# A convolution block of windowed attention and Fourier modes: the matrix products of a tick in another order, and V in 64x64 tiles

## The chip, the cores and the metric

The program runs on the 8 cores of one Trainium2 chip. Two cores share one of the four images. The metric is the device time in microseconds of the slowest core.

## The reference

Input `x` is (4, 512, 512, 64) in fp32. Layer 0 normalises the channels in groups of two over the image, cuts it into windows of 8x8 pixels, and runs attention inside each window (64 tokens, 4 heads of 16 channels); layer 1 normalises again and multiplies 32 x 17 Fourier modes by weights. Both are added to their input.

```python
x = x + attention(_gn(x), ...)      # layer 0
x = x + modes(_gn(x), ...)          # layer 1: rfftn, 32x17 modes, irfftn
...
x = x + modulator[None]                                   # one window: (64 tokens, 64 channels)
qkv = jnp.einsum('bnc,dc->bnd', x, w_qkv) + b_qkv
attn = jnp.einsum('bhnd,bhmd->bhnm', q, k)
attn = jax.nn.softmax(attn, axis=-1)
out = jnp.einsum('bhnm,bhmd->bhnd', attn, v)
out = jnp.einsum('bnc,dc->bnd', out, w_proj) + b_proj
```

## The kernel before

Four passes. `pass1` sums the image for the statistics, `pass2` does layer 0 and the width part of the Fourier transform, `pass3` the height part, the mode product and the way back, `pass4` the inverse width part and the output. Each core runs `pass2` over all 64 strips (8 rows of pixels) of its image and stores half of them.

A strip holds 32 pairs of windows. The two windows of a pair, a and b, lie in the partitions 0 to 63 and 64 to 127, one channel each. Four pairs make a tile, 8 tiles a strip, and one **tick** handles one tile per stage, so `pass2` is `for s in range(S + 3): for c in range(NC): tick(s, c)` on every engine, with `NC` = 8. Stages of different tiles overlap: in tick c, TensorE (PE) projects tile c, computes the scores of tile c-2, transposes tile c-3 and multiplies the values of tile c-4.

The path of a tile: `project_qk` and `project_v` (PE); `move_qk`, ScalarE (ACT), copies q and k from PSUM and adds a bias, `spread_v` (ACT, four copies) puts V by head into `v_diag`; `mask_k`, GpSimd (POOL), writes k per head; `scores` (PE); `less_maximum` of half 0 and half 1, VectorE (DVE), a reduction `peak` and a difference `shifted` each; `turn` (PE) transposes the differences through the identity; `exponentials` (ACT) writes `probs`; `values` (PE) multiplies by `v_diag` and then by `ones_diag` for the sums; `inverse_sums` (ACT, logarithm and exponential); `normalise` (DVE) writes `heads`. One to two strips later `project_out` (PE) makes one row of output per tick and `residual` (DVE) adds it to `xs`; `square` (ACT, every second tick) and `add_square`, `fold`, `add_modulator` (POOL) serve the statistics, the transform and the next strip. `width_transform` (PE, in ticks 2 and 6 of a strip) and `move_modes` (ACT) make the Fourier modes of a strip.

The order on each engine is written out by hand in its `tick`; each engine runs its own queue in order, and `wait_item` counts semaphores for the dependences between them. PSUM has eight banks: two for q, k, modes and output (`qk_banks`), four for scores (`score_banks`, of which `turn` overwrites the first two), one for values and sums, one for V.

The weights of V, `w_in[:, 2]`, are block diagonal over the windows a and b, so half of them is zero; `project_v` multiplies by all 128 x 128.

## Time and profile before

| | us |
|---|---|
| median of 3 timed runs | 2890.35 |
| lowest, highest | 2889.16, 3195.73 |
| the profiled execution, its own time | 2881.33 |
| its span on the slowest core | 2879.6 |
| spans of the 8 cores | 2869.8 to 2879.6 |

The page and the rows are of core 2, the slowest of the profiled execution. Its own time is 1.7 us more than the span; the median of the timed runs is 9.0 us more than its own time. The pass that the diff touches lies between about 240 and 2600 us of the span.

### The profile page before, as it was taken

How to read it: one execution, taken by the hardware profiler on the slowest of the kernel's cores; microseconds unless marked ns; L12 is line 12 of the kernel's file. 1: busy time of each engine (PE TensorE's matmuls, PEld its weight loads, DVE VectorE, ACT ScalarE, POOL GpSimd, SP SyncE). 2: the span in 40 equal slices, each digit the busy share in tenths (PEclk: the TensorE clock that was granted, in tenths of full speed). 3: DMA queues.
4: the chain of work that ended last, by engine and by line, in shares of the span. 5: the costliest groups of instructions: out<-in, count | busy, mean ns of one | idle time of the engine just before them, and what ended most of it. 6: DMA issues, size and time to landing. Idle time of an engine off the chain costs nothing. (4 is left out here: it accounts for less than half of the span.)

```text
span 2879.6 us, 138026 instructions; the slowest of 8 cores (2869.8 to 2879.6 us)
## 1 busy us (share of the span) xinstructions
PE 2741.9 (95%) x57838; PEld 1948.0 (68%) x57838; DVE 2015.3 (70%) x3383; ACT 2063.7 (72%) x5095; POOL 1556.8 (54%) x2058
## 2 busy tenths in 40 slices
PE   8888999999999999999999999999999999997995
PEld 1116777777777777777777777777777777775753
DVE  8995677777777777777777777777677777771254
ACT  5656788888888888878888877777778888871210
POOL 0004666666666666666666666666666666652000
PEclk9998999999999999999999999999999999996555
DMA  9993222222222222222223333333333233215699
GB/s 311 336 322 101 86 95 64 64 64 60 64 64 64 62 63 63 64 61 63 64 79 93 93 90 89 88 92 89 85 90 91 89 92 91 73 52 180 241 330 332
DMA packets 135802, 330.51 MB, mean 115 GB/s; under 512 B 33620, under 2 KB 34516, under 8 KB 118808
## 3 DMA queue, kind: packets, MB, share of 16 engines
q1 hardware_dynamic: 135192, 321.69, 35.2%
q8 instruction: 467, 7.65, 1.1%
q14 instruction: 143, 1.17, 0.2%
HBM read 254.26 MB, written 67.37 MB: 112 GB/s over the span
## 5 line engine op out<-in xcount | busy, mean ns | idle before, releaser
L792 DVE TENSOR_REDUCE peak<-score_banks 128x8 f32<-128x512 f32 x1024 | 701.8, 685 | 576.5 <-PE score_banks L587 576.5
L865 POOL TENSOR_SCALAR k_heads<-qk_sb,b_q,head_mask 128x256 f32<-128x256 f32 x1024 | 557.9, 555 | 604.6 <-ACT qk_sb L741 604.5
L796 DVE TENSOR_TENSOR shifted<-score_banks,peak 128x512 f32<-128x512 f32 x1024 | 708.0, 691 | 35.1
L741 ACT ACTIVATE qk_sb<-qk_banks,b_q 128x512 f32<-128x512 f32 x512 | 353.5, 691 | 411.7 <-PE qk_banks L558 387.4
L603 PE MATMUL score_banks<-ident,shifted 128*128 128x128 f32 x4096 | 561.5, 280 | 9.0 <-issue 5.1
L729 ACT ACTIVATE v_diag<-v_bank 64x128 f32<-64x128 f32 x2048 | 552.2, 270 | 18.3
L703 ACT ACTIVATE probs<-score_banks 128x512 f32<-128x512 f32 x1024 | 551.1, 595 | 9.9 <-PE score_banks L603 9.2
L603 PEld LDWEIGHTS score_banks<-ident,shifted 128*128 128x128 f32 x4096 | 439.3, 141 | 103.0 <-DVE shifted L796 69.6
L891 POOL TENSOR_TENSOR sum_sq<-sum_sq,sq 128x512 f32<-128x512 f32 x256 | 326.3, 1274 | 234.6 <-ACT sq L751 228.9
L900 POOL TENSOR_TENSOR shared<-shared,mod_cur 128x512 f32<-128x512 f32 x256 | 325.3, 1271 | 197.6 <-DVE w_qk L842 197.6
L587 PEld LDWEIGHTS score_banks<-k_heads,qk_sb 32*64 32x64 f32 x16384 | 238.9, 131 | 223.9 <-issue 212.9
L659 PE MATMUL qk_banks<-w_out,heads 128*128 128x128 f32 x2048 | 367.7, 303 | 6.2 <-DVE xs L828 6.2
L587 PE MATMUL score_banks<-k_heads,qk_sb 32*64 32x128 f32 x16384 | 360.6, 281 | 7.3 <-ACT probs L703 0.8
L879 POOL TENSOR_TENSOR folded<-xs 128x256 f32<-128x256 f32 x512 | 361.7, 728 | 5.9 <-DVE xs L828 5.9
L558 PE MATMUL qk_banks<-shared,w_qk 64*64 64x128 f32 x8192 | 350.0, 283 | 9.3 <-issue 9.2
L620 PE MATMUL value_bank<-probs,v_diag 128*32 128x64 f32 x16384 | 337.0, 222 | 3.2 <-issue 2.4
L659 PEld LDWEIGHTS qk_banks<-w_out,heads 128*128 128x128 f32 x2048 | 269.7, 192 | 95.7 <-issue 91.5
L570 PE MATMUL v_bank<-w_v,shared 128*128 128x128 f32 x2048 | 315.8, 277 | 9.1 <-ACT v_diag L729 5.1
L629 PE MATMUL value_bank<-probs,ones_diag 128*32 128x256 f32 x4096 | 317.2, 380 | 0.6 <-issue 0.6
L620 PEld LDWEIGHTS value_bank<-probs,v_diag 128*32 128x32 f32 x16384 | 253.4, 109 | 89.7 <-issue 89.3
L570 PEld LDWEIGHTS v_bank<-w_v,shared 128*128 128x128 f32 x2048 | 271.8, 193 | 12.2 <-issue 9.4
L558 PEld LDWEIGHTS qk_banks<-shared,w_qk 64*64 64x64 f32 x8192 | 221.8, 133 | 73.3 <-issue 11.7
(127 smaller groups left out, 2318.8 us busy)
## 6 DMA issues: line engine op xcount, KB each, us to landing
p_x<-in_x SPq DMA_DIRECT2D x64, 1024.0 KB, 7.7
shared<-in_x_t SPq DMA_DIRECT2D x256, 256.0 KB, 3.2
xs<-in_x SPq DMA_DIRECT2D x256, 256.0 KB, 3.0
x<-xs SPq DMA_DIRECT2D x112, 256.0 KB, 4.5
room<-in_w_mix SPq DMA_DIRECT2D x6, 2176.0 KB, 17.1
shared<-x SPq DMA_DIRECT2D x8, 1024.0 KB, 20.9
early_w<-x SPq DMA_DIRECT2D x8, 1024.0 KB, 18.7
room<-x SPq DMA_DIRECT2D x8, 1024.0 KB, 16.7
```

What stands on the lines that cost most here:

```text
L558: last = nc.tensor.matmul(qk_banks[to:to + 64, o:o + P], w_qk[rows, i, 64 * ab:64 * ab + 64], tok[rows, odd::2, :], start=True, stop=True)
L570: last = nc.tensor.matmul(v_bank[:, (2 + q) * P:(3 + q) * P], tok, w_v[:], start=True, stop=True)
L587: last = nc.tensor.matmul(score_banks[to:to + 64, o:o + P], qk_sb[rows, t % 4, odd, 0, twin, :], k_heads[rows, t % 4, odd, twin].rearrange ...
L603: last = nc.tensor.transpose(score_banks[:, o:o + P], shifted[:, t % 2, u, g, twin].rearrange("p h n -> p (h n)"), ident[:])
L620: nc.tensor.matmul(value_bank[o:o + 32, pair * N:pair * N + N], v_diag[:, t % NC, 2 * pair + g, ab].rearrange("p h k -> p (h k)"), probs[: ...
L659: last = nc.tensor.matmul(qk_banks[:, 512 * i + 3 * P:512 * i + 4 * P], tok, w_out[:], start=True, stop=True)
L703: nc.scalar.activation(probs[:, t % 2, u].rearrange("p w g a n -> p (w g a n)"), score_banks[:, 512 * u:512 * u + 512], ACT.Exp)\
L729: last = nc.scalar.activation(dst[:, :, odd, :, h, :], src[:, :, h], ACT.Copy)
L792: nc.vector.tensor_reduce(peak[:, t % 2, half], rows, axis=AX.X, op=ALU.max).then_inc(peak_ok, 1)
L796: nc.vector.tensor_tensor(shifted[:, t % 2, half].rearrange("p g w h n -> p g (w h) n"), rows, peak[:, t % 2, half].unsqueeze(3).to_broadc ...
L865: last = nc.gpsimd.tensor_scalar(k_heads[:, c % 4, :, :, h, :], qk_sb[:, c % 4, :, 1], b_q[:, 1:2], head_mask[:, h:h + 1], ALU.add, ALU.mult)
L879: last = nc.gpsimd.tensor_tensor(folded[:, eo, rows].rearrange("p r i c -> p (r i) c"), side(0), side(1), op)
```

## The change

On PE a tick now runs `scores`, `width_transform` (in ticks 2 and 6), `values`, `turn` in two halves, `project_out`, `project_v`, `project_qk`. V is made of 8 products of 64x64 with the 64 columns of each window's own weights, in place of 2 of 128x128. The results of q/k, V and output share the two `proj_banks`, each row half of the array with a bank of its own; the first half of the transposes has a bank of its own (`turn_bank`), the second goes into the first of the score banks, and the width modes into the last of them. The evacuation of tile c (`spread_v`, `move_qk`) and `mask_k` come in tick c+1, `normalise` one tick earlier. `project_out` waits for both evacuations of the tile before, `spread_v` for the residual, the residual for q/k. The exponentials and the transposes have a semaphore per half.

```diff
-        w_v = sb("w_v", [P, P])
+        w_v = sb("w_v", [P, C])
...
-        qk_banks, score_banks = bank("qk_banks", 2), bank("score_banks", 4)
-        value_bank, v_bank = bank("value_bank"), bank("v_bank")
+        proj_banks, score_banks = bank("proj_banks", 2), bank("score_banks", 4)
+        value_bank, turn_bank = bank("value_bank"), bank("turn_bank")
+        qk_out, v_out, heads_out = (proj_banks[:].rearrange("p (b n) -> p b n", b=2)[:, :, lo:hi]
+                                    for lo, hi in ((0, 2 * P), (2 * P, 3 * P), (3 * P, 4 * P)))
+        v_out = v_out.rearrange("p b (h u m) -> p b h u m", h=2, u=UN)
+        modes_out = score_banks[:, 3 * 512 + 2 * P:3 * 512 + 3 * P]
...
-                wait_item(pe, xt_sum, s, -1, NG, c // 2 + 1)
-                wait_item(pe, qk_ok, s, -1, NC, c)
...
-            def project_v(s, c):
-                if not live(s, -1, c):
-                    return
-                wait_item(pe, xt_sum, s, -1, NG, c // 2 + 1)
-                wait_item(pe, vd_ok, s, -1, NC, c)
-                for q in range(2):
-                    tok = xt[:, (s - 1) % XT, CH * c + 2 * q:CH * c + 2 * q + 2].rearrange("p w n -> p (w n)")
-                    last = nc.tensor.matmul(v_bank[:, (2 + q) * P:(3 + q) * P], tok, w_v[:], start=True, stop=True)
-                last.then_inc(v_ps, 1)
...
-                    for odd in range(2):
+                    for ab in range(2):
                         for half in range(2):
                             for g in range(2):
                                 rows = slice(64 * half + 32 * g, 64 * half + 32 * g + 32)
-                                to, o = 64 * (half ^ odd), 512 * (2 * half + g) + P * twin
+                                to, o = 64 * ab, 512 * (2 * half + g) + P * twin
...
-            def turn(s, t):
-                if not live(s, -1, t):
...
-                wait_item(pe, shift_ok, s, -1, 2 * NC, 2 * t + (3 if live(s, -1, t + 1) else 2))
-                for u in range(UN):
-                    wait_item(pe, probs_ok, s, -1, NU, UN * t + u - 1)
...
-                    last.then_inc(turn_ps, 1)
+            def width_transform(s, half):
+                if not live(s, -3):
...
+                if not live(s, -1, 4 * half):
+                    pe.wait_ge(shift_ok, 2 * NC * S)
...
+            def turn(s, t, u):
+                if not live(s, -1, t):
+                    return
+                if u == 0:
+                    wait_item(pe, probs_ok[0], s, -1, NC, t)
+                    wait_item(pe, shift_ok, s, -1, 2 * NC, 2 * t + 1)
+                else:
+                    wait_item(pe, shift_ok, s, -1, 2 * NC, 2 * t + (3 if live(s, -1, t + 1) else 2))
+                    wait_item(pe, probs_ok[1], s, -1, NC, t)
+                for twin in range(UP):
+                    for g in range(2):
+                        o = (2 * twin + g) * P
+                        last = nc.tensor.transpose((turn_bank, score_banks)[u][:, o:o + P],
+                                                   shifted[:, t % 2, u, g, twin].rearrange("p h n -> p (h n)"),
+                                                   ident[:])
+                last.then_inc(turn_ps[u], 1)
...
-                wait_item(pe, heads_ok, s, off, NC, NC)
-                wait_item(pe, x1_ok, s, off, PS, r)
                 if live(s, -1, c - 1):
                     wait_item(pe, qk_ok, s, -1, NC, c)
+                    wait_item(pe, vd_ok, s, -1, NC, c)
+                wait_item(pe, x1_ok, s, off, PS, r)
+                wait_item(pe, heads_ok, s, off, NC, NC)
...
+            def project_v(s, c):
+                if not live(s, -1, c):
...
+                wait_item(pe, qk_ok, s, -1, NC, c)
+                wait_item(pe, vd_ok, s, -1, NC, c)
+                wait_item(pe, xt_sum, s, -1, NG, c // 2 + 1)
+                for pair in range(CH):
+                    to = 64 * (pair % 2)
+                    for ab in range(2):
+                        rows = slice(64 * ab, 64 * ab + 64)
+                        nc.tensor.matmul(v_out[to:to + 64, ab, :, pair // 2], xt[rows, (s - 1) % XT, CH * c + pair, :],
+                                         w_v[rows, :], start=True, stop=True)
+            def project_qk(s, c):
+                if not live(s, -1, c):
+                    return
+                tok = xt[:, (s - 1) % XT, CH * c:CH * (c + 1), :]
+                for i in range(2):
+                    for odd in range(2):
+                        for ab in range(2):
+                            rows, to = slice(64 * ab, 64 * ab + 64), 64 * (ab ^ odd)
+                            last = nc.tensor.matmul(qk_out[to:to + 64, ab, P * i:P * i + P], w_qk[rows, i, 64 * ab:64 * ab + 64],
+                                                    tok[rows, odd::2, :], start=True, stop=True)
+                last.then_inc(qk_ps, 1)
             def tick(s, c):
                 scores(s, c - 2)
-                if c in (3, 7) and live(s, -3):
-                    wait_item(pe, y_ok, s, -3, 2, c // 4 + 1)
+                if c in (2, 6):
+                    width_transform(s, c // 4)
+                values(s, c - 4)
+                turn(s, c - 3, 0)
+                turn(s, c - 3, 1)
                 project_out(s, c)
                 project_v(s, c)
                 project_qk(s, c)
-                if c in (2, 6):
-                    width_transform(s, c // 4)
-                turn(s, c - 3)
-                values(s, c - 4)
...
+            def spread_v(s, t):
...
+                off, r = ended(t % NC)
+                strip = s if t >= 0 else s - 1
+                wait_item(act, qk_ps, s, -1, NC, t + 1)
+                if live(strip, off):
+                    wait_item(act, x1_ok, strip, off, PS, r + 1)
+                wait_item(act, value_ps, s, -1, NC, t - 7)
+                for odd in range(2):
+                    for h in range(2):
+                        src = v_out[64 * odd:64 * odd + 64, :, h].rearrange("p b u (g k) -> p b (u g) k", k=HD)
+                        dst = v_diag[64 * h:64 * h + 64, t % NC, :, odd].rearrange("p b u g h k -> p b (u g) h k")
+                        last = nc.scalar.activation(dst[:, :, :, h, :], src, ACT.Copy)
+                last.then_inc(vd_ok, 1)
...
+            def move_qk(s, t):
...
+                wait_item(act, qk_ps, s, -1, NC, t + 1)
...
+            def exponentials(s, t, u):
...
+                wait_item(act, turn_ps[u], s, -1, NC, t + 1)
+                wait_item(act, value_ps, s, -1, NC, t - 1)
+                nc.scalar.activation(probs[:, t % 2, u].rearrange("p w g a n -> p (w g a n)"),
+                                     score_banks[:, 0:512] if u else turn_bank[:], ACT.Exp).then_inc(probs_ok[u], 1)
...
             def tick(s, c):
-                move_qk(s, c)
+                spread_v(s, c - 1)
                 if c in (2, 6):
                     move_modes(s, c // 4)
-                exponentials(s, c - 3)
-                spread_v(s, c)
+                move_qk(s, c - 1)
                 inverse_sums(s, c - 4)
+                exponentials(s, c - 3, 1)
+                exponentials(s, c - 3, 0)
                 if c % 2 == 1:
                     square(s, c)
...
+            def less_maximum(s, c, half):
+                t = c - 2
                 if not live(s, -1, t):
                     return
+                if half == 1 and c in (2, 6) and live(s, -3):
+                    wait_item(dve, y_ok, s, -3, 2, c // 4 + 1)
                 wait_item(dve, score_ps, s, -1, NC, t + 1)
                 rows = score_banks[:, 1024 * half:1024 * half + 1024].rearrange("p (g a n) -> p g a n", g=2, n=N)[:, :, 0:CH]
                 nc.vector.tensor_reduce(peak[:, t % 2, half], rows, axis=AX.X, op=ALU.max).then_inc(peak_ok, 1)
                 wait_item(dve, peak_ok, s, -1, 2 * NC, 2 * t + half + 1)
-                wait_item(dve, turn_ps, s, -1, NU, UN * (t - 1))
+                wait_item(dve, turn_ps[half], s, -1, NC, t - 1)
...
+                if live(s, -1, c):
+                    wait_item(dve, qk_ps, s, -1, NC, c + 1)
                 wait_item(dve, out_ps, s, off, PS, r + 1)
-                if live(s, -1, c):
-                    wait_item(dve, qk_ok, s, -1, NC, c + 1)
-                if c in (2, 6) and live(s, -3):
-                    wait_item(dve, y_ok, s, -3, 2, c // 4 + 1)
                 slot = (s + off) % RING
                 if r == 0:
                     dve.wait_ge(loaded[slot], ((s + off) // RING + 1) * 16 * NG)
                 row = xs[:, slot, r].rearrange("p i a c -> p i (a c)")
-                nc.vector.tensor_tensor(row, halves(3 * P, 4 * P), row, ALU.add)\
+                nc.vector.tensor_tensor(row, heads_out, row, ALU.add)\
                     .then_inc(x1_ok, 1)
             def tick(s, c):
-                less_maximum(s, c - 2, 0)
-                normalise(s, c - 5)
-                less_maximum(s, c - 2, 1)
+                less_maximum(s, c, 0)
+                less_maximum(s, c, 1)
+                normalise(s, c - 4)
                 residual(s, c)
...
-                mask_k(s, c)
+                mask_k(s, c - 1)
```

The order on PE, one plain tick from its scores on. Before:

```order
L587 MATMUL score_banks<-k_heads,qk_sb 64x128 x16
L659 MATMUL qk_banks<-w_out,heads 128x128 x2
L570 MATMUL v_bank<-w_v,shared 128x128 x2
L558 MATMUL qk_banks<-shared,w_qk 64x128 x8
L603 MATMUL score_banks<-ident,shifted 128x128 x8
L620 MATMUL value_bank<-probs,v_diag 32x64 x16
L629 MATMUL value_bank<-probs,ones_diag 32x256 x4
L587 MATMUL score_banks<-k_heads,qk_sb 64x128 x16
```

After:

```order
L561 MATMUL score_banks<-k_heads,qk_sb 64x128 x16
L596 MATMUL value_bank<-probs,v_diag 32x64 x16
L605 MATMUL value_bank<-probs,ones_diag 32x256 x4
L622 MATMUL turn_bank<-ident,shifted 128x128 x4
L622 MATMUL score_banks<-ident,shifted 128x128 x4
L639 MATMUL proj_banks<-w_out,heads 128x128 x2
L653 MATMUL proj_banks<-w_v,shared 64x2x32 x8
L665 MATMUL proj_banks<-shared,w_qk 64x128 x8
```

The eight transposes of L603 stood between q/k and the values; as L622 they stand in two groups of four behind the sums, next to the output of L639. V (L570) was two products of 128x128 behind the output, and is eight (L653) ahead of q/k.

The order on ACT, a tick with a square. Before:

```order
L741 ACTIVATE qk_sb<-qk_banks,b_q 128x512
L703 ACTIVATE probs<-score_banks 128x512 x2
L729 ACTIVATE v_diag<-v_bank 64x2x4x16 x4
L714 ACTIVATE log_sum<-value_bank 128x256
L717 ACTIVATE inv_sum<-log_sum 128x256
L751 ACTIVATE sq<-xs 128x512
L741 ACTIVATE qk_sb<-qk_banks,b_q 128x512
```

After:

```order
L714 ACTIVATE v_diag<-proj_banks 64x2x4x16 x4
L724 ACTIVATE qk_sb<-proj_banks,b_q 128x512
L745 ACTIVATE log_sum<-value_bank 128x256
L748 ACTIVATE inv_sum<-log_sum 128x256
L756 ACTIVATE probs<-score_banks 128x512
L756 ACTIVATE probs<-turn_bank 128x512
L766 ACTIVATE sq<-xs 128x512
L714 ACTIVATE v_diag<-proj_banks 64x2x4x16 x4
```

The copies of V (`v_diag`) stood behind the exponentials and now open the tick, ahead of the copy of q/k; the exponentials moved behind the inverse sums, the second half first.

The order on DVE with its waits, a tick. Before:

```order
L792 TENSOR_REDUCE peak<-score_banks 128x8 [waits score_ps]
L796 TENSOR_TENSOR shifted<-score_banks,peak 128x512 [waits turn_ps,peak_ok]
L810 TENSOR_TENSOR heads<-value_bank,inv_sum 128x4x16x4 [waits inv_ok]
L792 TENSOR_REDUCE peak<-score_banks 128x8 [waits score_ps]
L796 TENSOR_TENSOR shifted<-score_banks,peak 128x512 [waits turn_ps,peak_ok]
L828 TENSOR_TENSOR xs<-qk_banks,xs 128x256 [waits qk_ok,out_ps]
```

After:

```order
L801 TENSOR_REDUCE peak<-score_banks 128x8 [waits score_ps]
L805 TENSOR_TENSOR shifted<-score_banks,peak 128x512 [waits turn_ps0,peak_ok]
L801 TENSOR_REDUCE peak<-score_banks 128x8 [waits score_ps]
L805 TENSOR_TENSOR shifted<-score_banks,peak 128x512 [waits turn_ps1,peak_ok]
L819 TENSOR_TENSOR heads<-value_bank,inv_sum 128x4x16x4 [waits inv_ok]
L835 TENSOR_TENSOR xs<-proj_banks,xs 128x256 [waits out_ps,qk_ps]
```

The product for `heads` moved from between the halves to behind them, and the residual waits for q/k on PE (`qk_ps`), where it waited for their copy on ACT (`qk_ok`).

## Rows read from the trace of the kernel before

**Rows 1.** The page: span, busy time and share of each engine, granted clock.

```profile
span 2879.6 us, 138026 instructions; the slowest of 8 cores (2869.8 to 2879.6 us)
...
PE 2741.9 (95%) x57838; PEld 1948.0 (68%) x57838; DVE 2015.3 (70%) x3383; ACT 2063.7 (72%) x5095; POOL 1556.8 (54%) x2058
...
PEclk9998999999999999999999999999999999996555
```

**Rows 2.** Stretch: PE, PEld, DVE, ACT, POOL busy us; clock; DMA share; GB/s.

```profile
300.00:2500.00 2200.00, 2170.42 (x51489) 1633.68 (x51488) 1599.64 (x2859) 1772.60 (x4649) 1444.68 (x1907) 1.00 0.26 78
```

**Rows 3.** Waits from 700 to 2100 us: us in total, times, longest.

```profile
POOL k_heads L865 <- ACT qk_sb L741: 346.5, 235, 2.9
DVE peak L792 <- PE score_banks L587: 331.0, 304, 2.2
```

**Rows 4.** Timeline of PE: start us, length us, engine, line, what.

```profile
1213.66 0.69 PE L587 MATMUL score_banks<-k_heads,qk_sb 32*64 32x128 f32 x32
1214.28 0.71 PE L659 MATMUL qk_banks<-w_out,heads 128*128 128x128 f32 x4
1214.83 0.61 PE L570 MATMUL v_bank<-w_v,shared 128*128 128x128 f32 x4
1215.37 0.67 PE L558 MATMUL qk_banks<-shared,w_qk 64*64 64x128 f32 x16
1215.96 1.09 PE L603 MATMUL score_banks<-ident,shifted 128*128 128x128 f32 x8
1216.99 0.65 PE L620 MATMUL value_bank<-probs,v_diag 128*32 128x64 f32 x32
1217.46 0.61 PE L629 MATMUL value_bank<-probs,ones_diag 128*32 128x256 f32 x8
1218.00 0.69 PE L587 MATMUL score_banks<-k_heads,qk_sb 32*64 32x128 f32 x32
...
1220.31 0.64 PE L644 MATMUL qk_banks<-folded,fwd_w 128*32 128x128 f32 x16
1220.89 1.09 PE L603 MATMUL score_banks<-ident,shifted 128*128 128x128 f32 x8
...
1230.26 0.48 PE L558 MATMUL qk_banks<-shared,w_qk 64*64 64x128 f32 x9 [0.71 <-issue]
```

**Rows 5.** Timeline of the other engines in the same tick.

```profile
1213.29 1.11 ACT L729 ACTIVATE v_diag<-v_bank 64x128 f32<-64x128 f32 x4
...
1214.43 0.38 ACT L714 ACTIVATE log_sum<-value_bank 128x256 f32<-128x256 f32 x1
1214.46 0.69 DVE L792 TENSOR_REDUCE peak<-score_banks 128x8 f32<-128x512 f32 x1 [0.95 <-PE score_banks L587]
...
1214.85 0.42 ACT L717 ACTIVATE inv_sum<-log_sum 128x256 f32<-128x256 f32 x1
1215.18 0.69 DVE L796 TENSOR_TENSOR shifted<-score_banks,peak 128x512 f32<-128x512 f32 x1
...
1215.79 0.41 DVE L810 TENSOR_TENSOR heads<-value_bank,inv_sum 128x256 f32<-128x256 f32 x1
...
1216.10 0.69 ACT L741 ACTIVATE qk_sb<-qk_banks,b_q 128x512 f32<-128x512 f32 x1 [0.84 <-PE qk_banks L558]
...
1216.69 1.07 ACT L703 ACTIVATE probs<-score_banks 128x512 f32<-128x512 f32 x2
...
1217.00 1.09 POOL L865 TENSOR_SCALAR k_heads<-qk_sb,b_q,head_mask 128x256 f32<-128x256 f32 x2 [1.76 <-ACT qk_sb L741]
...
1217.44 0.41 DVE L828 TENSOR_TENSOR xs<-qk_banks,xs 128x256 f32<-128x256 f32 x1
```

**Rows 6.** The page's costliest groups: busy us, mean ns, idle before.

```profile
L741 ACT ACTIVATE qk_sb<-qk_banks,b_q 128x512 f32<-128x512 f32 x512 | 353.5, 691 | 411.7 <-PE qk_banks L558 387.4
...
L703 ACT ACTIVATE probs<-score_banks 128x512 f32<-128x512 f32 x1024 | 551.1, 595 | 9.9 <-PE score_banks L603 9.2
```

More of the change, by code:

```diff
@@ L398, in pass2 @@
     DIAG_SET = 6
-    SET_STEPS = 4
+    SET_STEPS = 5
     HQ = S * PS // min(P, S * PS)
@@ L610, in values @@
                     return
-                wait_item(pe, probs_ok, s, -1, NU, UN * t + UN)
+                wait_item(pe, heads_ok, s, -1, NC, t)
+                for u in range(UN):
+                    wait_item(pe, probs_ok[u], s, -1, NC, t + 1)
                 wait_item(pe, vd_ok, s, -1, NC, t + 1)
-                wait_item(pe, heads_ok, s, -1, NC, t)
                 for pair in range(CH):
```

127 lines of the change are left out of this document (48 added, 79 removed).

## The prediction

> **What bounds the kernel now.** Read the page first for the shape of the run [rows 1]: the span is 2879.6 us, TensorE (PE) is busy 95% of it, and its clock is at its upper level (2.4 GHz) in all slices but the last few. The edit touches the second pass only, which is the long middle. There [rows 2] PE is busy 2170 of 2200 us at a granted clock of 1.00, ScalarE (ACT) 1773, VectorE (DVE) 1600, GpSimd (POOL) 1445. Then the waits of the pass [rows 3]: DVE waits for the scores in every tick, 331 us in 1400 us, and POOL for ACT; no wait of PE of that size is there. So PE's own stream sets the tick. The same rows count the ticks: 304 waits, one per tick, in 1400 us, so a tick lasts 4.605 us and a strip of 8 ticks 36.84 us.
>
> The timeline of one plain tick [rows 4] shows where PE spends it, from first product to first product: scores 0.62, output 0.55, V 0.54, q and k 0.60, transposes 1.02, values 0.47, sums 0.55 (to 1218.00, with 1217.46 as start), 4.35 in all. An fp32 product is two records, a transpose one. The products of one shape follow each other closely; where the shape changes (32x64, 128x128, 64x64, 128x128, 128x32, 32x64: five changes in a tick) the next group starts later. One sees it in equals: scores and q/k stand four passes deep on each tile, as output and V do, but each has a change at both ends and takes 0.60 to 0.62, while output and V share one shape, have a change at one end each, and take 0.55 and 0.54. The width transform, in two ticks of eight, adds 0.58 (1220.31 to 1220.89). From these pieces a strip is 6 x 4.35 + 2 x 4.93 = 35.96 us; the other 0.88 us is stalls such as the 0.71 us inside q/k at 1230.26.
>
> **The change, part by part.** Times below count from the first score product of a tick.
>
> V in 64x64. Before, 4 passes of 128 columns, one after another. After, 16 passes of 64 columns over four tiles, so 4 passes deep. The nearest row is the values group, 64 columns, 32 passes on four tiles, 8 deep: 0.47 [rows 4]. Half of that is 0.24; I take 0.25. The upper bound is a pass that doesn't get shorter with its columns (weights of 64 columns must be loaded behind each, where values load 32): then 4 deep costs as much as 8 deep of values, 0.47. The lower bound is 0.22.
>
> Fewer changes. The new order is scores, values and sums, eight transposes with output, V with q/k: four changes. Pieces, each with its row [rows 4]: scores 0.62; values 0.47; sums 0.55; transposes 1.02 less the 0.06 to 0.07 that one end without a change saves, 0.95; output, now in the middle of its shape and with a change behind it, like V before, 0.54; V 0.25; q/k, entered without a change, 0.54. Sum 3.92 us against 4.35. Whether a transpose can be followed by an ordinary product without a gap no row shows, since before none was; the bounds are 0 and 0.2, and I take 0, as the operands have the same shape.
>
> The width transform stands between scores and values. It has the shape of values (128x32), so it adds no change: four passes deep of 128 columns, 0.44 to 0.48 in place of 0.58. Such a tick costs PE 4.37.
>
> The wait that the new order brings. The second half of the transposes goes into the bank that this tick's scores fill, so it waits until DVE has taken maximum and difference of half 0. Before, that wait (1215.18 + 0.69 = 1215.87 against the start at 1215.96) was covered by output, V and q/k. Now values, sums and four transposes stand there. DVE [rows 5]: the reduction starts 0.80 after the scores' first product (1214.46 against 1213.66 [rows 4]), the difference 0.72 after that, and lasts 0.69: ready at 2.21, and the step to PE is at most 0.09, so 2.28. PE gets there at 0.62 + 0.47 + 0.55 + 0.47 = 2.11. It waits 0.17 us, and behind that wait stand the four transposes, output, V, q/k and the next scores. From the resumed transposes: 0.49 + 0.54 + 0.25 + 0.54 = 1.82. **A plain tick is then 2.28 + 1.82 = 4.10 us.** In a width tick PE arrives at 2.11 + 0.45 = 2.56, the wait is covered, and the tick is 4.37.
>
> ACT and its chain into output. Output now waits for both evacuations of the previous tick's q/k and V, since all three share two banks, and the evacuation of V waits for the residual of DVE. q/k of the tick before end 0.07 after the scores start (V before: 0.61 long, 0.54 to the next start [rows 4]). Then the step to DVE 0.11 (scores end 1214.35, reduction 1214.46), residual 0.41, a step of 0.10, four V copies 1.14 to the next start (1213.29 to 1214.43), the q/k copy 0.69, a step of 0.07: output may load at 0.07 + 0.11 + 0.41 + 0.10 + 1.14 + 0.69 + 0.07 = 2.59 [rows 5]. PE comes to it at 2.28 + 0.39 = 2.67. Covered, by 0.08 us only. The copies now read two banks. The two-bank q/k copy takes 691 ns where the one-bank exponential of as many elements takes 595 [rows 6], but the residual from two banks takes the same 0.41 as the product for the heads from one [rows 5]; so 0 to 0.10 each, and I take 0, because the q/k copy also adds a bias and the V copies don't.
>
> POOL masks k one tick earlier than it is needed, not two: q/k copied at 2.52, a step of 0.21 (1216.79 to 1217.00), 1.09 of work: 3.82, against scores at 4.10. Covered. ACT's work of a tick, start to start, is 1.14 + 0.59 + 0.42 + 0.42 + 1.07 = 3.64, and with a square (about 0.6, every second tick) 4.2 as an upper bound, since neighbours overlap; it fits. DVE's is two halves of 1.33, heads 0.41 and residual 0.41, 3.48; the residual comes before the scores end, as long as it ends before 0.80, and it does, at 0.59. In a width tick DVE's half 1 waits for the copy of the modes, which ends near 2.15, when half 1 would start at 2.13: nothing.
>
> Banks. Before, both row halves of the array wrote q/k into one bank at a time; now each has its own. The rows show no penalty for the old way: 16 passes of q/k in one bank, 0.60, against 32 passes of scores with every row tile in its own bank, 0.62, both four deep [rows 4]. The Trainium skill, TensorEngine Tiling (Array Packing), section Gotcha 1: PSUM Pressure, says that different row tiles cannot access one PSUM bank at the same time. By that rule q/k would have been taking turns and could lose up to half, some 0.3 us a tick, which over 512 ticks would bring the time to about 2570 us; the trace speaks against it, and the sum gives it nothing.
>
> The sum: a strip after is 6 x 4.10 + 2 x 4.37 + 0.88 (stalls as before) = 34.22 us, 2.62 less than 36.84. Times 64 strips: 168 us. First and third pass are untouched. The profiled execution took 2881.33 us, so 2713; the median of the timed runs stands 9.0 higher, 2890.35 - 168 = **2722 us**. Bounds of its small terms (step to PE 0.04 or 0.15, stalls 0.4 or 1.2) give 2680 to 2770.
>
> **The rivals.**
> Better than that: some of the stalls fall into PE's new wait, the plain tick is 4.05, the width tick 4.30 and stalls 0.3: 33.2 a strip, 233 us less, 2657. For it: 0.17 us of every tick is slack in front of the second transposes. Against: stalls strike anywhere.
>
> The narrow V is no cheaper per pass (0.47): plain 4.32, width 4.59, strip 35.98, 55 us less, 2835. For it: the doubled weight load per pass. Against: scores load 64 columns too and keep 0.62.
>
> A gap between transposes and output, 0.2: plain 4.30, width 4.57, strip 35.82, 65 us less, 2825. The change would then have five changes of mode, as before. For it: transposes are loaded differently in their records (one record each, not two). Nothing else.
>
> Slower: the evacuation becomes the bound. Every 0.1 us that one of four V copies gains moves output by 0.4, of which 0.08 is covered. At 0.10 each plain ticks are 4.10 + 0.40 - 0.08 = 4.42; in width ticks the copy of the modes (0.16 to the next start) goes ahead too, and 4.37 becomes 4.49; strip 36.38: 2861, no change. Past 0.11 each the strip is over 36.84, and with 0.15 each (two banks, and waits of ACT for the residual) it is 4.62 and 4.69, 37.98 a strip, 73 us more: **2963**. For it: ACT is at 81% already [rows 2], and the chain has 0.08 us to spare. Against: copies of DVE cost the same from two banks as from one. The Trainium skill, same page, section PSUM Bottleneck, says that tiling speeds up TensorE but not the evacuation of PSUM, which may then be the bottleneck; the wait for DVE in my forecast and this rival are that rule at work, and before, the trace does not show it, as PE waits for nobody.
>
> **How the numbers follow.** Forecast 0.52; better 0.14; V no cheaper 0.11; gap after the transposes 0.08; evacuation at no change 0.06, and slower by over 2% 0.05; 0.04 is left for what I don't see, half of it faster. The range reaches from 2655, the better case, to 2835, the two cases of a step that saves nothing. The measurement tells about 2% from no change, so faster means under 2832.5: forecast, better, the gap, a third of V and half the unseen, 0.80; slower 0.06; between them 0.14.
>
> **What would show it.** Right: PE's share stays near 95%; starts in a plain tick of 0.62, 0.47, 0.55, 0.47, then a wait of PE's transposes for the difference of DVE in six ticks of eight, 0.1 to 0.2 us each, some 0.25 for V; ACT's share rises. Wrong: V takes 0.4 or more; output waits for the q/k copy of ACT; a V copy is over 0.30 us; a gap stands between transposes and output; scores wait for POOL; or PE's clock falls from its upper level in the middle.

## The result, and the profile after

The changed kernel takes **2807.24 us** (median of 4 runs, 2793.16 to 2813.66) against 2890.35 before; the ratio is 0.9708, interval 0.9637 to 0.9779: faster by 2.9%, some 83 us. The forecast was 168 us. Two runs of the kernel before (3195.73 and 3040.77 us) were in a slower state of the chip, and such runs stand in no ratio and in no time given below. The profiled execution is the one of 2813.04 us, and the rows are of its slowest core, core 2.

The page after, as in [rows 1], and its instruction queue:

```profile
span 2811.3 us, 151198 instructions; the slowest of 8 cores (2772.7 to 2811.3 us)
...
PE 2576.7 (92%) x63982; PEld 1818.8 (65%) x63982; DVE 2054.8 (73%) x3384; ACT 2103.8 (75%) x5095; POOL 1564.8 (56%) x2058
...
PEclk9998999999999999999999999999999999996765
...
q8 instruction: 519, 8.50, 1.3%
```

The stretch of [rows 2], after:

```profile
300.00:2500.00 2200.00, 2093.06 (x58605) 1570.78 (x58609) 1679.26 (x2930) 1854.68 (x4759) 1482.88 (x1951) 1.00 0.30 78
```

PE was busy 98.7% of this stretch and is busy 95.1% now, at the same granted clock of 1.00 (of its two levels the upper one). It idles 107 us, where it idled 30.

The waits of the stretch of [rows 3], after; "issue" is time for which the profile shows no other engine as the cause:

```profile
POOL k_heads L876 <- ACT qk_sb L724: 226.6, 313, 2.5
...
DVE peak L801 <- PE score_banks L561: 100.6, 313, 2.4
...
PE value_bank L596 <- issue: 34.3, 50, 2.2
PEld score_banks L622 <- DVE shifted L805: 33.4, 160, 0.2
...
PE score_banks L561 <- issue: 16.5, 22, 2.0
...
PE value_bank L605 <- issue: 5.1, 9, 1.0
PE score_banks L580 <- issue: 3.5, 3, 1.5
PE turn_bank L622 <- issue: 1.2, 4, 0.5
```

313 waits of DVE, one a tick, in 1400 us: a tick lasts 4.473 us and a strip 35.78, where 34.22 was forecast. The five rows of PE for "issue" are the surprise: **60.6 us in 88 waits**. Before, the same rows were

```profile
PEld score_banks L603 <- DVE shifted L796: 39.2, 223, 0.9
...
PE qk_banks L558 <- issue: 7.1, 10, 1.2
PE qk_banks L644 <- issue: 4.7, 6, 1.5
PE value_bank L620 <- issue: 0.9, 3, 0.5
...
PE score_banks L587 <- issue: 0.5, 1, 0.5
PE score_banks L603 <- issue: 0.3, 1, 0.3
```

13.5 us in 21. This sum, from 700 to 2100 us of core 2 (in every kernel, also where another core was the slowest), is called the **stalls** below. It is a lower bound, as a pause that the busy time of running products covers is not in it. A row of a wait for `shifted` stands in both kernels (39.2 us before, 33.4 after), so by itself it doesn't show the new wait; the timeline does.

PE's timeline after, a plain tick with a stall and a later one without any, to be read beside [rows 4]:

```profile
1215.43 0.62 PE L665 MATMUL proj_banks<-shared,w_qk 64*64 64x128 f32 x16
1215.98 0.69 PE L561 MATMUL score_banks<-k_heads,qk_sb 32*64 32x128 f32 x32
1216.60 0.64 PE L596 MATMUL value_bank<-probs,v_diag 128*32 128x64 f32 x29
1218.11 0.25 PE L596 MATMUL value_bank<-probs,v_diag 128*32 128x64 f32 x2 [0.87 <-issue]
...
1234.61 0.69 PE L561 MATMUL score_banks<-k_heads,qk_sb 32*64 32x128 f32 x32
1235.23 0.66 PE L596 MATMUL value_bank<-probs,v_diag 128*32 128x64 f32 x32
1235.70 0.61 PE L605 MATMUL value_bank<-probs,ones_diag 128*32 128x256 f32 x8
1236.25 0.69 PE L622 MATMUL turn_bank<-ident,shifted 128*128 128x128 f32 x4
1236.88 0.66 PE L622 MATMUL score_banks<-ident,shifted 128*128 128x128 f32 x4
1237.37 0.61 PE L639 MATMUL proj_banks<-w_out,heads 128*128 128x128 f32 x4
1237.91 0.46 PE L653 MATMUL proj_banks<-w_v,shared 64*64 64x64 f32 x16
1238.19 0.62 PE L665 MATMUL proj_banks<-shared,w_qk 64*64 64x128 f32 x16
1238.74 0.69 PE L561 MATMUL score_banks<-k_heads,qk_sb 32*64 32x128 f32 x32
```

The tick without a stall lasts 4.13 us. V starts at 1237.91 and q/k at 1238.19: 0.28 us where it was 0.54. Output (0.54) and q/k (0.55) have the forecast's lengths. The second transposes start 2.27 us into the tick, where 2.28 was forecast. In the tick with the stall the values stop after 29 of 32 products and go on after 0.87 us of idle time, though no product of this group but the first waits for another engine. The other engines in the tick without a stall, to compare with [rows 5]:

```profile
1235.26 1.12 ACT L714 ACTIVATE v_diag<-proj_banks 64x128 f32<-64x128 f32 x4 [0.61 <-PE proj_banks L665]
...
1236.14 0.69 DVE L805 TENSOR_TENSOR shifted<-score_banks,peak 128x512 f32<-128x512 f32 x1
...
1236.40 0.69 ACT L724 ACTIVATE qk_sb<-proj_banks,b_q 128x512 f32<-128x512 f32 x1
```

DVE's difference of half 0 ends at 1236.83, and the second transposes start 0.05 us later: that is the wait that the forecast put there. The q/k copy ends at 1237.09, 0.28 before output starts. The evacuation, out of two banks, takes what it took (1.12 us for four copies).

Over 340 ticks in the middle of the second pass, taken from the records (first score product to first score product), the median plain tick is 4.135 us after and 4.347 before, the median width tick 4.377 after. A strip of median ticks is 6 x 4.135 + 2 x 4.377 = 33.56 us; the measured mean is 35.81 after. Before, the two are 36.17 and 36.91. So what a strip loses over its median ticks rose from 0.74 to 2.25 us.

### The profile page after: what moved, and what is told of

Read it like the earlier page. It is cut to its first block and busy times, and to the rows that moved or that the text cites. A ratio compares the mean times of both kernels' runs of the same rounds, so it can differ in the third digit from the quotient of the medians.

```text
span 2811.3 us, 151198 instructions; the slowest of 8 cores (2772.7 to 2811.3 us)
## 1 busy us (share of the span) xinstructions
PE 2576.7 (92%) x63982; PEld 1818.8 (65%) x63982; DVE 2054.8 (73%) x3384; ACT 2103.8 (75%) x5095; POOL 1564.8 (56%) x2058
## 5 line engine op out<-in xcount | busy, mean ns | idle before, releaser
L714 ACT ACTIVATE v_diag<-proj_banks 64x128 f32<-64x128 f32 x2048 | 555.2, 271 | 236.4 <-PE proj_banks L665 180.8
L835 DVE TENSOR_TENSOR xs<-proj_banks,xs 128x256 f32<-128x256 f32 x512 | 217.0, 424 | 306.2 <-PE proj_banks L665 293.3
L724 ACT ACTIVATE qk_sb<-proj_banks,b_q 128x512 f32<-128x512 f32 x512 | 351.1, 686 | 9.6
L622 PEld LDWEIGHTS turn_bank<-ident,shifted 128*128 128x128 f32 x2048 | 215.2, 140 | 217.2 <-issue 217.0
L622 PE MATMUL turn_bank<-ident,shifted 128*128 128x128 f32 x2048 | 337.9, 287 | 4.5 <-issue 4.2
L756 ACT ACTIVATE probs<-score_banks 128x512 f32<-128x512 f32 x512 | 300.0, 586 | 41.7 <-PE score_banks L622 39.3
L622 PE MATMUL score_banks<-ident,shifted 128*128 128x128 f32 x2048 | 324.9, 281 | 1.2 <-issue 0.6
L639 PE MATMUL proj_banks<-w_out,heads 128*128 128x128 f32 x2048 | 318.7, 279 | 4.2 <-DVE xs L835 4.2
L665 PE MATMUL proj_banks<-shared,w_qk 64*64 64x128 f32 x8192 | 320.8, 271 | 1.2 <-issue 1.1
L756 ACT ACTIVATE probs<-turn_bank 128x512 f32<-128x512 f32 x512 | 302.1, 590 | 0.0
L639 PEld LDWEIGHTS proj_banks<-w_out,heads 128*128 128x128 f32 x2048 | 272.7, 194 | 9.1 <-DVE xs L835 6.0
```

What stands on the lines that cost most here:

```text
L622: last = nc.tensor.transpose((turn_bank, score_banks)[u][:, o:o + P], shifted[:, t % 2, u, g, twin].rearrange("p h n -> p (h n)"), ident[:])
L639: last = nc.tensor.matmul(heads_out[:, i], tok, w_out[:], start=True, stop=True)
L714: last = nc.scalar.activation(dst[:, :, :, h, :], src, ACT.Copy)
L724: nc.scalar.activation(qk_sb[:, t % 4].rearrange("p o i w n -> p o (i w n)"), qk_out, ACT.Identity, bias=b_q[:, 0:1]).then_inc(qk_ok, 1)
L756: nc.scalar.activation(probs[:, t % 2, u].rearrange("p w g a n -> p (w g a n)"), score_banks[:, 0:512] if u else turn_bank[:], ACT.Exp).th ...
```

## What the stalls are

On PE, number all products and weight loads with the semaphore operations between them, in their order. In the stretch of 1400 us, every clear pause inside a group of equal products falls on one place of this count: 29 of 29 before, and 98 of 98 after, leave a remainder of 187 or 188 when divided by 256 (pauses of more than 0.2 us beyond the step that nine in ten of the group stay under). The queue that carries instructions shows why 256. Its rows for 700 to 2100 us (packets, MB, share), before:

```profile
q8 instruction: 265, 4.34, 1.3%
```

and after:

```profile
q8 instruction: 305, 5.00, 1.6%
```

A packet is 5.00 MB / 305 = 16.4 KB. PE and its weight loads have 37513 + 37517 records in that stretch, 246 a packet, the semaphore operations making up the rest: one packet brings 256 instructions of 64 bytes. For the stall at 1218.11, the same view for the 0.2 us from 1215.4 to 1215.6 has one packet start:

```profile
q8 instruction: 1, 0.02, 41.8%
```

0.418 x 16 engines x 0.2 us = 1.34 us long. So it ended at about 1216.8, and PE went on 1.3 us after that, 2.6 us after the packet had started. Over all stalls after, PE goes on 1.37 us (median; 1.22 to 1.57 in nine of ten) after the end of such a packet and 2.43 after its start; before, 1.40 and 2.33. The packet of the next block starts a median of some 90 records into the current one, which leaves about 166 records. **PE stalls where those pass in less than the 2.3 us that a block takes from its packet's start to its use.** In the order after, V, q/k, scores and values stand in a row: 16 + 16 + 32 + 32 passes with as many weight loads, 192 records in 0.28 + 0.55 + 0.62 + 0.47 = 1.9 us. Before, thin groups stood between the dense ones: output and V (8 records and 0.55 us each) behind the scores, the transposes (16 records, 1.02 us) ahead of the values. That is the theory (density). Its rivals are that more instructions simply mean more packets, and each packet has its chance of a stall (count), and that only the mean number of instructions per us matters (rate).

## The experiments

All ratios are against the kernel before in runs on the same chip. Ticks are medians and strips means over 340 ticks. The last column is counted from the records: the share of places in PE's stream from which 166 records pass in less than 2.3 us. The expectations count something wider than the stalls, all pauses at the borders of blocks over 340 ticks (21 us before, 80 after); the second table, at the end of this section, has these sums for 700 to 2100 us.

| kernel | ratio (95%) | plain tick | mean strip | stalls, us (times) | packets | dense places |
|---|---|---|---|---|---|---|
| before | 1 | 4.347 | 36.91 | 13.5 (21) | 265 | 0 |
| after, again | 0.974 (0.969 to 0.980) | 4.135 | 35.80 | 61.2 (88) | 304 | 0.24 |
| order alone | 0.979 (0.977 to 0.981) | 4.347 | 35.99 | 14.9 (32) | 274 | 0.16 |
| first transposes ahead of values | 0.980 (0.975 to 0.985) | 4.136 | 35.96 | 48.2 (71) | 304 | 0.15 |
| the same in plain ticks only | 0.971 (0.969 to 0.974) | 4.135 | 35.77 | 46.4 (82) | 306 | 0.20 |
| before, q/k in twice the products | 1.009 (1.005 to 1.013) | 4.436 | 37.16 | 0 (0) | 301 | 0 |
| before, half the scores in twice | 1.061 (1.058 to 1.065) | 4.640 | 40.31 | 29.8 (33) | 281 | 0.13 |
| after, loads doubled | 1.013 (1.010 to 1.016) | 4.241 | 37.06 | 91.6 (108) | 294 | 0.22 |
| before, loads doubled | 1.016 (1.012 to 1.020) | 4.347 | 37.72 | 30.0 (38) | 259 | 0 |

**After, again, on the chip of the first experiments.** No edit.

> The changed kernel once more, as the partner of the other kernels of this call. Its undisturbed plain tick should again be 4.13 us and its width tick 4.38, against 4.35 and 5.01 before, and the time 2.9% under the kernel before. All theories expect the same here: PE's stalls inside a group of products, which the trace puts down to issue, again near 110 us in the second pass of core 2 or its like, where the kernel before has near 25.

2825.46 us, and the same profile: 61.2 us of stalls.

**The order alone.** The new order, banks and waits, with V as two products of 128x128 again (its weights and its copies go back with it).

```diff
-                for pair in range(CH):
-                    to = 64 * (pair % 2)
-                    for ab in range(2):
-                        rows = slice(64 * ab, 64 * ab + 64)
-                        nc.tensor.matmul(v_out[to:to + 64, ab, :, pair // 2], xt[rows, (s - 1) % XT, CH * c + pair, :],
-                                         w_v[rows, :], start=True, stop=True)
+                for q in range(2):
+                    tok = xt[:, (s - 1) % XT, CH * c + 2 * q:CH * c + 2 * q + 2].rearrange("p w n -> p (w n)")
+                    nc.tensor.matmul(v_out[:, q], tok, w_v[:], start=True, stop=True)
```

> The new order alone: the changed kernel with V again as two products of 128x128 (24 records fewer per tick, as many as the kernel before). Undisturbed tick by the rows: 2.28 + 0.49 + 0.44 (output, no change at either end) + 0.54 (V) + 0.60 (q/k) = 4.35 us, the width tick 4.62, so without stalls the strip is 35.3 us. What the trace has shown so far: PE's instructions come in blocks of 256 records, a stall falls only on such a border, the next block is fetched from some 90 records into the current one, and it is there 2.2 to 2.4 us after its fetch begins. Theory A, density (a block's last 166 records must take longer than that): in this order 176 records of q/k, scores, values and sums follow each other in 2.2 us, so stalls stay above those of the kernel before (34 borders, 21 us, on core 2 in 340 ticks), 35 to 80 us, and the time is within 1.5% of the kernel before. Theory B2, rate (only the mean of records per us counts, 50 per us as before): 15 to 30 us of stalls, the time 0 to 2% under the kernel before.

2838.87 us. Its PE timeline, a plain tick:

```profile
1202.78 0.69 PE L560 MATMUL score_banks<-k_heads,qk_sb 32*64 32x128 f32 x32
1203.40 0.65 PE L595 MATMUL value_bank<-probs,v_diag 128*32 128x64 f32 x32
1203.87 0.61 PE L604 MATMUL value_bank<-probs,ones_diag 128*32 128x256 f32 x8
1204.42 0.66 PE L621 MATMUL turn_bank<-ident,shifted 128*128 128x128 f32 x4
1205.05 0.66 PE L621 MATMUL score_banks<-ident,shifted 128*128 128x128 f32 x4
1205.54 0.61 PE L638 MATMUL proj_banks<-w_out,heads 128*128 128x128 f32 x4
1205.99 0.61 PE L650 MATMUL proj_banks<-w_v,shared 128*128 128x128 f32 x4
1206.53 0.67 PE L661 MATMUL proj_banks<-shared,w_qk 64*64 64x128 f32 x16
1207.13 0.69 PE L560 MATMUL score_banks<-k_heads,qk_sb 32*64 32x128 f32 x32
```

This gives the forecast's pieces one by one: 0.62, 0.47, 0.55, then 0.63 for four transposes and the wait (0.14 of it), 0.49, output 0.45 (output and V share a shape here), V 0.54, q/k 0.60. A plain tick is 4.35, no shorter than before (what the order saves here, the wait takes); the gain is in the width ticks, 4.59 against 5.04 in the median. And the stalls stay at 14.9 us, with 208 products and weight loads in a plain tick, as before. So the order without the small products of V brings most of the gain, 2.1% against 2.6% with them. The small V takes 0.21 us out of every undisturbed tick, but the mean strip only falls from 35.99 to 35.80 us, and the intervals of the two ratios overlap: the stalls that come with it eat nearly all that it saves. The expectation by density, that the order itself brings stalls of 35 to 80 us, fell. The one by rate, 15 to 30 us and a time 0 to 2% under before, came true here (27 us of pauses), and density as the last column counts it does not explain this kernel: 0.16 of its places are dense.

**The first transposes ahead of the values.** Eight sparse records are put between scores and values.

```diff
                 scores(s, c - 2)
+                turn(s, c - 3, 0)
                 if c in (2, 6):
                     width_transform(s, c // 4)
                 values(s, c - 4)
-                turn(s, c - 3, 0)
                 turn(s, c - 3, 1)
```

> The changed kernel with one move on PE: the first half of the transposes stands between scores and the width transform or the values, no longer behind the sums. Same instructions, one change of shape more (two in a width tick's neighbourhood, but still five in a tick). Theory A, density: PE runs out of instructions because V, q/k, scores, values and sums, 208 records without a sparse group between them, go by faster than the next 16 KB of instructions come; with 8 sparse transposes in the middle the run is cut to 128 and 80 records, and the stalls fall back to 20 to 50 us. Since the wait for the difference of DVE (0.17 us) hides the extra change, the plain tick stays 4.13, the width tick becomes 4.58, and the time is 40 to 70 us under the changed kernel, 2735 to 2770. Theory B, count: the 24 added records per tick are the cause, wherever they stand: stalls stay over 90 us, the time is 0 to 20 us above the changed kernel. Theory C, slower fetches by the traffic of the DMA queues: as B.

2838.49 us, where density had expected 2735 to 2770:

```profile
1206.98 0.69 PE L561 MATMUL score_banks<-k_heads,qk_sb 32*64 32x128 f32 x32
1207.61 0.66 PE L622 MATMUL turn_bank<-ident,shifted 128*128 128x128 f32 x4
1208.19 0.64 PE L580 MATMUL score_banks<-folded,fwd_w 128*32 128x128 f32 x16
...
1211.51 0.69 PE L561 MATMUL score_banks<-k_heads,qk_sb 32*64 32x128 f32 x32
```

The plain tick stays at 4.136 although one more change of shape stands in it: DVE sets its length, and the wait for it shrinks by what the change of shape costs. The width tick has no such slack and is longer (1206.98 to 1211.51, 4.53 us). Stalls fall from 61.2 to 48.2 (pauses from 88 to 70, where 20 to 50 was expected), and the two sides cancel: 0.980. The time is where count had put it (0 to 20 us above after), though the fall of the stalls is not.

**The same in plain ticks only**, the old place in width ticks:

```diff
+                wide = c in (2, 6) and live(s, -3)
                 scores(s, c - 2)
+                if not wide:
+                    turn(s, c - 3, 0)
                 if c in (2, 6):
                     width_transform(s, c // 4)
                 values(s, c - 4)
-                turn(s, c - 3, 0)
+                if wide:
+                    turn(s, c - 3, 0)
                 turn(s, c - 3, 1)
```

> The changed kernel with the first half of the transposes between scores and values in plain ticks only; width ticks keep the new order. The kernel that moved it in all ticks had 64 us of stalls on core 2 in 340 ticks against 80, and paid 0.2 us in each width tick. Theory A, density: stalls near 64 us with the plain tick at 4.13 and the width tick at 4.38; the time is 5 to 30 us under the changed kernel in the same run. Theory B2, rate: no fewer stalls than the changed kernel, same time.

2812.54 us, ratio 0.9711: the best ratio in these runs, and not to be told from after (0.9743, interval 0.9687 to 0.9799). So less density gave fewer stalls in both kernels (48.2 and 46.4 us), and in neither a measurable gain of time.

**More instructions, without density and with it.** Both start from the kernel before and add 32 PE records a tick without work: the first cuts the q/k products in two, the second half of the scores.

```diff
-                            last = nc.tensor.matmul(qk_banks[to:to + 64, o:o + P], w_qk[rows, i, 64 * ab:64 * ab + 64],
-                                                    tok[rows, odd::2, :], start=True, stop=True)
+                            for w in range(2):
+                                last = nc.tensor.matmul(qk_banks[to:to + 64, o + N * w:o + N * w + N],
+                                                        w_qk[rows, i, 64 * ab:64 * ab + 64],
+                                                        tok[rows, odd + 2 * w, :], start=True, stop=True)
```

```diff
-                                last = nc.tensor.matmul(score_banks[to:to + 64, o:o + P],
-                                                        qk_sb[rows, t % 4, odd, 0, twin, :],
-                                                        k_heads[rows, t % 4, odd, twin].rearrange("p h n -> p (h n)"),
+                                for h in range(2) if twin == 0 else (slice(0, 2),):
+                                    at = (o + N * h, N) if twin == 0 else (o, P)
...
+                                    last = nc.tensor.matmul(score_banks[to:to + 64, at[0]:at[0] + at[1]],
+                                                            qk_sb[rows, t % 4, odd, 0, twin, :], k_part,
```

> The kernel before with each q/k product cut into two of 64 columns: 16 products in place of 8, 32 records more per tick, more than the change adds (24), in a place with sparse groups on both sides (V before it, transposes behind). Array work is the same, 4 rounds of 109 ns becoming 8 of 56. Theory A, density: the plain tick stays at 4.35 and the stalls grow little, to 25 to 45 us, so the time is within 1% of the kernel before. Theory B, count: stalls of 110 us or more, the time 80 to 110 us above the kernel before, some 3% slower. Theory C: as before, within 1%.

> The kernel before with half of the score products cut into two of 64 columns: 8 products and 32 records more per tick, the same count as the kernel with q/k cut, but inside the run of values, sums and scores, which grows from 144 to 176 records without a sparse group. Theory A, density: clearly more stalls than with q/k cut, 60 to 120 us, time 1 to 3% above the kernel before. Theory B, count: the same stalls as with q/k cut. Theory C: none of both changes anything.

The first takes 2916.67 us. It needs as many packets as after (301 against 305) and has **no stall** from 700 to 2100 us: not one row of PE for "issue", and 2 us of pauses, where density had expected 25 to 45. By the count of packets, and by their rate (55 instructions per us, as after), it should stall as after does. Its extra records stand in q/k, between V and the transposes, which are thin. But the zero owes something to where its blocks end. A strip of this kernel has 2044 PE instructions, 7.98 blocks of 256, so from strip to strip the borders hardly move, and in this stretch none falls on the places 76 to 156 of a tick (counted from the scores), where V and q/k stand. From 300 to 700 us they stand on the places 117 to 181, and there the same core loses 7.5 us in 8 waits (before: 4.5 in 3; after: 21.8 in 24). Over the whole stretch from 300 to 2500 us the sums are 7.5 us here, 22.8 before and 104.9 after, so count, which wanted as much as after, fell; that density alone gives the zero is not shown. Its tick costs 0.09 more, as q/k take 0.69 instead of 0.60:

```profile
1205.87 0.76 PE L559 MATMUL qk_banks<-shared,w_qk 64*64 64x64 f32 x32
1206.56 1.09 PE L605 MATMUL score_banks<-ident,shifted 128*128 128x128 f32 x8
```

The second, 3072.16 us, puts as many records into the scores, next to values and sums. Stalls: 29.8 us, twice those of before; the pauses, 41 us, are fewer than the 60 to 120 expected; the time is 6.1% above before where 1 to 3% was expected. Most of that is not stalls: its tick is 0.29 longer (some 150 us in 512 ticks), since the scores themselves now take 0.91:

```profile
1204.91 0.98 PE L591 MATMUL score_banks<-k_heads,qk_sb 32*64 32x64 f32 x48
1205.82 0.71 PE L662 MATMUL qk_banks<-w_out,heads 128*128 128x128 f32 x4
```

**More traffic.** A second load of the same size stands behind each load of `xs`, into a buffer that nobody reads; the first kernel is after, the second before.

```diff
                         load_xs(s + 1, g)
+                        if s >= RING - 1:
+                            extra[0] += 1
+                            if extra[0] > 1:
+                                sp.wait_ge(more, (extra[0] - 1) * 16)
+                            sp.dma_start(scratch[:], ext["x"][image(s + 1, S)][:, ROW // NG * g:ROW // NG * (g + 1)])\
+                                .then_inc(more, 16)
```

> The changed kernel with a second copy of every load of xs in the second pass, into a scratch tile that nothing reads: 61 strips x 4 x 256 KB more traffic from HBM. Theory C, traffic (the fetch of instructions is late because data packets stand before it): the fetch starts later, stalls grow by half or more, the time rises by 40 us or more over the changed kernel. Theory A with the fetch time fixed: stalls as in the changed kernel within 15 us, the time within 1%.

> The kernel before with the same added loads. Theory C: the stalls grow by the same factor as in the changed kernel, from 21 us on core 2 in 340 ticks to 30 to 60. Theory A with the fetch time fixed: no change, the time within 0.5% of the kernel before.

After with doubled loads, 2931.75 us:

```profile
1202.17 0.69 PE L571 MATMUL score_banks<-k_heads,qk_sb 32*64 32x128 f32 x32
...
1206.30 0.69 PE L571 MATMUL score_banks<-k_heads,qk_sb 32*64 32x128 f32 x32
```

```profile
PE value_bank L606 <- issue: 45.7, 49, 2.9
...
PE score_banks L571 <- issue: 27.2, 34, 2.6
```

Stalls rise from 61.2 to 91.6 us in after and from 13.5 to 30.0 us in before (2942.75 us). A tick without a stall still lasts 4.13 us (1202.17 to 1206.30) and 4.35; only stalls in more than half of its plain ticks lift the median of the first kernel to 4.241. The packet of the next block starts later: a median of 2.1 us into a block instead of 1.7 in the kernel before, and 1.7 instead of 1.55 in after. So the fetch shares something with the data, and traffic is a second price beside density. Per strip, stalls do not carry all of the loss (37.06 against 35.80): the rest was not split.

**Block by block.** Density as counted above takes every packet to start 90 records into the block before. The traces show each packet's own start. A block lacks 2.43 us (the median from a packet's start to PE's going on, after) less the time that the rest of the block before takes undisturbed, if that is shorter. The undisturbed time is the median of each step over the strips. Summed over the blocks from 700 to 2100 us, beside the pauses over 0.13 us that PE makes at the borders, and the share of packets that start late (over 130 records in):

| kernel | lacking, us | pauses, us | late packets |
|---|---|---|---|
| before | 32 | 22 | 0.28 |
| after | 90 | 88 | 0.15 |
| order alone | 36 | 27 | 0.23 |
| first transposes ahead of values | 79 | 70 | 0.18 |
| the same in plain ticks only | 89 | 76 | 0.20 |
| before, q/k in twice the products | 5 | 2 | 0.06 |
| before, half the scores in twice | 38 | 41 | 0.09 |
| after, loads doubled | 129 | 127 | 0.34 |
| before, loads doubled | 46 | 46 | 0.38 |

With the starts as they were, the rule puts all nine kernels in the order of their pauses and comes near the sums. In after, the 80 blocks whose packet starts over 110 records in have 52 of the 88 us. So density is one factor of two: a stall needs a packet that starts late for the speed at which the records behind it pass.

## Why the prediction was wrong

Each of its steps, against what was measured:

- *V in 64x64 at 0.25*: 0.28 to the first q/k product (1237.91 to 1238.19), and 0.23 between the weight loads. Right, and the rival with 0.47 is out.
- *No gap between transposes and output*: 0.49 from the second transposes to output, as forecast, and no gap. Right, and that rival is out.
- *The wait for DVE*: there; the first transposes and the wait take 0.63 (1236.25 to 1236.88), and with 0.49 for four transposes without it, it is 0.14 us. Its row has 160 waits in some 235 plain ticks. Plain tick forecast 4.10, measured 4.135. Right.
- *Width tick 4.37*: 4.377. Right.
- *Evacuation from two banks costs nothing*: the V copy has a mean of 271 ns on the page after, the q/k copy 686, and PE's output waits for neither copy (4.2 us in the whole run, for the residual). Right, and the rival of a slower evacuation is out.
- *Stalls 0.88 a strip, as before*: **the step that failed.** What a strip loses over its median ticks was 0.74 us before and is 2.25 now. The term was also read a little wrong: the forecast's pieces give a width tick of 4.93 before, the median is 5.04, and 0.21 of the 0.88 was that and no stall.

The account for the profiled execution: forecast 168 us. The plain tick 0.035 longer than forecast costs 6 x 0.035 x 64 = 13. A strip of 35.78 against 33.56 in median ticks leaves 2.22 where the sum had 0.88, and 1.34 x 64 = 86. 168 - 13 - 86 = 69, and the spans differ by 2879.6 - 2811.3 = 68.3. Of the 1.34 us, the rows for "issue" on PE name 60.6 / 39.1 - 13.5 / 38.0 = 1.19 us (39.1 and 38.0 strips in 1400 us).

So the undisturbed ticks were forecast well, and half of the gain was given back as stalls of instruction supply. The forecast had seen such a stall (0.71 us inside q/k at 1230.26, [rows 4]) and taken the sum of them over as a constant; its rival "better" even had them shrink. It also held that stalls strike anywhere; they strike at the border of a block. The measured 2807 us lies inside the stated range, but near its upper end, which stood for a small V or a gap that saves nothing; neither was the reason. What it should have asked is what stops PE with every operand ready. The answer was in the profile before: a queue of instructions whose packets hold 256 of them, and a change that puts 192 records into 1.9 us.

There is a second, smaller part. The 8 spans lay within 10 us of each other before (2869.8 to 2879.6) and lie within 39 after (2772.7 to 2811.3). On the cores other than 2, the stalls after are 37.5 to 60.0 us. The metric is the slowest core, so it pays the largest sum: core 1 alone gained 2878.6 - 2772.7 = 106 us.

What stays open. Packets that start late (in the kernel before one in ten starts 3.3 us or more into its block) are one of the two factors, and what delays them was not found: the trace doesn't show what a packet waits for. It depends on the place in the tick. Over all cores before, at most 1% of the packets are late behind a border in the first 40 records of a tick, and 44 to 60% behind one in the records 80 to 160. Traffic makes it worse, and no run changes the place alone. V in 64x64 in the old order wasn't tried: into its one bank both row halves would write the same partitions at a time, so it needs another layout of the banks.

## What to carry to other kernels

When operands are there and TensorE still pauses, count instructions: many small products in a row can be limited by how fast instructions arrive, and a shape that saves columns but adds instructions can lose in supply what it saves in the array, as V in 64x64 did here. Before cutting products into tiles, sum up the instructions of the densest stretch of the order as well as of the tick. Putting long products between the short ones took 13 to 15 us off the stalls here and no measurable time off the kernel. Count also the instructions of a whole period of the loop: near a multiple of 256 the borders of the blocks stay on the same places, and one trace then shows only these. Never carry over "stalls as before" for an edit that changes the instruction stream.

## What the runs showed of the hardware

- TensorE's instructions come in packets of 16.4 KB, 256 instructions. A packet takes some 1.0 us on its queue (medians 0.98 before and 1.06 after). Where PE stalls for it, it goes on about 1.4 us after the packet's end, 2.3 to 2.4 us after its start.
- Traffic delays them: with data traffic up from 78 to 102 GB/s (mean from 700 to 2100 us) stalls rose from 61 to 92 us, and from 75 to 101 GB/s in the kernel before from 13.5 to 30 us.
- Weight loads and products of 64 columns: 16 passes on four tiles of 64x64 take 0.28 us, and 32 passes of q/k in 64 columns 0.69 where 16 of 128 columns take 0.60. The same cut on eight tiles of 32x64, for half of the scores, costs 0.29 us a tick.
- Two row halves that write one bank in different partitions lose nothing here: q/k took 0.60 before [rows 4] and 0.60 with a bank each in the kernel with the order alone (1206.53 to 1207.13). The Trainium skill, TensorEngine Tiling (Array Packing), section Gotcha 1: PSUM Pressure, has different row tiles unable to access one bank at the same time. For row halves that write different partitions of it, these two measurements don't bear that out.
